# One pool of seven PSUM banks dealt by a table, with a new order of work, in an attention and Fourier block

**Profiler page.** The page is one execution under the profiler, slowest core; times in us unless marked ns, Lnnn a source line. Parts: engine busy times, 40 slices in busy tenths (PEclk is TensorE's granted clock), DMA queues, the critical chain, the costliest instruction groups (busy, mean ns, idle before and its releaser), DMA issues.

```text
span 163.7 us, 4944 instructions; the slowest of 8 cores (161.8 to 163.7 us)
## 1 busy us (share of the span) xinstructions
PE 148.4 (91%) x2052; PEld 102.0 (62%) x2052; DVE 120.4 (74%) x202; ACT 105.0 (64%) x241; POOL 70.4 (43%) x95
## 2 busy tenths in 40 slices
PE   6883299986999999999999999999999999999982
PEld 6742296656666766656666665676756667676660
DVE  2748996989889999999999999998999922102011
ACT  3022073437987647866887777896698985896730
POOL 7302002992385829998609500950194003920000
PEclk9999758997899999999999999999999999999997
DMA  4899997000000000000000000001000000001000
GB/s 119 198 285 283 314 292 182 24 2 4 0 4 4 0 2 4 0 8 4 1 5 0 0 6 6 0 4 35 5 0 4 0 6 32 4 4 34 4 0 32
DMA packets 6438, 7.82 MB, mean 48 GB/s; under 512 B 912, under 2 KB 5648, under 8 KB 6416
## 3 DMA queue, kind: packets, MB, share of 16 engines
q1 hardware_dynamic: 6416, 7.51, 16.4%
HBM read 6.92 MB, written 0.52 MB: 45 GB/s over the span
## 4 chain that ended last, share of the span: by engine, by line
PE 72%; DVE 17%; DMA 5%; issue 2%; SPq 1%; ACT 1%; DVEq 0%; ACTq 0%
PE psO L814 20%; PE psS L798 18%; PE psA L782 12%; DVE pmax L596 6%; DMA x_sb<-x_keys 5%; PE psA L867 3%; PE psA L859 2%; PE psA L829 2%; PE psS L754 2%; PE psS L766 2%; PE psS L767 1%; PE psA L785 1%; PE psS L755 1%; PE psA L848 1%; PE psA L838 1%
## 5 line engine op out<-in xcount | busy, mean ns | idle before, releaser
L596 DVE TENSOR_REDUCE pmax<-psA 128x2 f32<-128x1024 f32 (+1 forms) x64 | 70.5, 1150 | 2.9 <-PE psA L782 1.7
L798 PE MATMUL psS<-q_st,k_st 64*128 64x512 f32 (+3 forms) x160 | 42.1, 427 | 0.1
L461 ACT ACTIVATE prob<-psS 128x512 f32<-128x512 f32 (+3 forms) x72 | 36.2, 560 | 7.1 <-PE psS L798 6.6
L782 PE MATMUL psA<-k_st,q_st 64*128 64x512 f32 (+3 forms) x160 | 36.1, 429 | 0.1
L461 ACT ACTIVATE x_sb<-psS 128x512 f32<-128x512 f32 (+3 forms) x48 | 22.9, 535 | 6.4 <-PE psS L798 6.1
L798 PEld LDWEIGHTS psS<-q_st,k_st 64*128 64x128 f32 x160 | 20.0, 185 | 10.3 <-issue 2.8
L385 POOL TENSOR_SCALAR x_sb<-x_sb 128x256 f32<-128x256 f32 x12 | 10.2, 848 | 32.3 <-ACT x_sb L461 32.3
L782 PEld LDWEIGHTS psA<-k_st,q_st 64*128 64x128 f32 x160 | 16.6, 192 | 7.6 <-issue 2.4
L461 ACT ACTIVATE turns<-psS 128x512 f32<-128x512 f32 (+3 forms) x40 | 17.4, 486 | 3.1 <-PE psS L798 2.7
L814 PE MATMUL psO<-prob,v_sb 128*17 128x128 f32 (+3 forms) x576 | 19.2, 265 | 0.0
L814 PEld LDWEIGHTS psO<-prob,v_sb 128*17 128x17 f32 x576 | 12.8, 97 | 6.0 <-issue 4.2
(11 more groups left out here) (93 smaller groups left out, 242.4 us busy)
## 6 DMA issues: line engine op xcount, KB each, us to landing
turns<-rope SPq DMA_DIRECT2D x4, 512.0 KB, 10.6
x_sb<-x_keys SPq DMA_DIRECT2D x3, 512.0 KB, 9.4
w<-w_freq SPq DMA_DIRECT2D x1, 516.0 KB, 10.9
x_sb<-x_keys SPq DMA_DIRECT2D x2, 256.0 KB, 3.9
dft_sb<-dft SPq DMA_DIRECT2D x1, 512.0 KB, 11.4
xo<-x_own SPq DMA_DIRECT2D x1, 512.0 KB, 14.6
out_rows<-xo SPq DMA_DIRECT2D x4, 128.0 KB, 1.7
wq_sb<-wq SPq DMA_DIRECT2D x1, 256.0 KB, 5.1
```

The costliest lines, as they stand in the source:

```text
L461: nc.scalar.activation(prob_slot(g)[:, h, 0:w], bank[:, 0:w], ACT.Exp).then_inc(S["s_free"], 1)
L596: nc.vector.reduce_max(flat[:, :, at], psA[:, two:two + 2, 0:w], AX.X).then_inc(S["a_free"], 1)
L782: last = mm(psA[:, two + h, at:at + w], q_st[half(h), p, b * CT + t, :, :].rearrange("j r q -> j (r q)"), k_st[half(h), p, first:first + w ...
L798: mm(bank[:, 0:R * w], k_st[half(h), p, t * P:(t + 1) * P], q_st[half(h), p, b * CT + s0 // QT:(b + 1) * CT, :, :].rearrange("j t r q -> j ...
```

**Old kernel.**

| | before |
|---|---|
| time, median of 3 runs | 164.58 us (164.46 to 165.02) |
| the profiled execution, its own time | 165.55 us |
| its span on the slowest core (core 0) | 163.7 us |
| spans of the 8 cores | 161.8 to 163.7 us |
| TensorE matmuls busy | 148.4 us, 91% |
| VectorE busy | 120.4 us, 74% |
| ScalarE busy | 105.0 us, 64% |
| GpSimd busy | 70.4 us, 43% |
| chain that ended last | TensorE 72%, VectorE 17%, DMA 5% |
| mean granted TensorE clock, core 0 | 0.963 of full speed |

**Task.**

```python
xn = _layernorm(x, axis=-1)                       # x: 2 x 2048 x 256
x = x + _L0_attn_ref(xn, wq, wk, wv, wo) + _L0_ffn_ref(xn, w_freq_real, w_freq_imag, bias)
...
    q, k = _apply_rope(q, cos, sin), _apply_rope(k, cos, sin)
    scores = jnp.einsum('bshd,bthd->bhst', q, k) * scale
    scores = jnp.where(causal[None, None, :, :], scores, jnp.float32(-jnp.inf))
    attn = jax.nn.softmax(scores, axis=-1)
    out = jnp.einsum('bhst,bthd->bshd', attn, v).reshape(Bx, Sx, Dx) @ wo
...
    y = jnp.real(jnp.fft.ifft(jnp.einsum('bnd,do->bno', jnp.fft.fft(x, axis=-1), w), axis=-1)) + bias
```

**Modification.** The two rings become one set of seven banks; the string BANKS deals a bank to each job (two to an a job), in the order of PLAN, and a job on TensorE waits for the engines that read the earlier users of its banks. PLAN is a new order. High parts (H) and low parts (L) are jobs of their own rather than tied to the rotation. The Fourier products and the outputs take one bank each. A job of four dummy products (w) is defined; PLAN has none of it, and the 18 dummy products at the start stay.

```diff
-    RING = 3
+    SHARED = 7
+    WARM_AGAIN = 4
...
-        "SrNXSttrNkuRmmXmSmtStraNkXuaaXFvttkstRauvtmmmmRaabbkbaabsvmbbapTambambbaabbuaabbpmvsRdbbappbbababbbe"
-        "pbbababbbMpppababmmsapaebbappabpbbapabbpabbbpabbbapbbapasmmbabppebabbappbbapbbapbbabpbbapbbabapbabbd"
-        "seabbappbbapbbappabbabpbbabpabbpbbababbppbabbapbbapbabbeesbabbapppbbappabbbappbabbpbbababbppbabbpeeb"
-        "abbappbbabpbabbpbbabapbbbppsepbbbeebbbpppbbbppbbeebbbppbbepbbbpppbbbeebbbppbbppbbbpppbbbppbbepppeeee"
+        "SrNXttSkrRLuNmmmmXtSSarNataukXRaTsXavtttHkLRFtbbbbammmmkaabHsbbpabpaapuabLapabRbmbbmmabamsHdbbabLbba"
+        "pbaavbbbbppbbaammsapbbapbbappabbMbppababbppabbbpebbabbapabadesmpabbauabbppbbameaabbppbbbabbbapbbapeb"
+        "abbaeesvababbppabbbpppababbppbabbeepaabbppbabbppabbbappbabbaebbpabbaevsababbppabbbppbbabbppabbbbepab"
+        "babppbabbapbbabpbabbappabbbbbpppeesbbbbbbbpppppbbbbbbppppbbebbbbbbeebbbbbbpppppbbbbbbppppbbbbbbepppp"
+        "pppeeee"
+    )
+    BANKS = (
+        "0123456012345601623460152652653420165342563401205612301456234012563425346012562534012560341256034560"
+        "1234560145236401562340125634120345603412563401256030146235014652346012453603612034560123450164235640"
+        "1234506231064512306145062301456231260346501263450126345601234015623401562013456203415620561234015620"
+        "3412560134205612340563124056321405632140563214056321045632104563210456"
     )
...
+            "H": [("high", c) for c in HI_ACT],
+            "L": [("low", c) for c in range(NC)],
+            "w": [("warm", k) for k in range(PLAN.count("w"))],
...
+        digits = [int(k) for k in BANKS]
+        bank_of, before, user = {}, {}, {}
+
+        def take(job, n):
+            bank_of[job] = [digits.pop(0) for _ in range(n)]
+            before[job] = [user[k] for k in bank_of[job] if k in user]
+            for k in bank_of[job]:
+                user[k] = job
+
         for letter in PLAN:
             job = jobs[letter].pop(0)
             kind = job[0]
-            if letter in "tkuvmabpsed":
+            if letter in "tkuvmabpsedw":
                 pe.append(job)
+            if kind == "mix":
+                take(("out", LAST), 1)
+            elif letter in "tkuvmbsed" and job != ("out", LAST):
+                take(job, 1)
+            elif letter == "a":
+                take(job, PAIRS)
...
-            if letter in "rT" or letter == "R" and job[1] in HI_ACT:
+            if letter in "rTH":
                 act.append(job)
-            if letter == "R" and job[1] in LO_POOL:
-                pool.append(job)
+            if letter == "L":
+                (pool if job[1] in LO_POOL else dve).append(job)
...
-        psA = pb("psA", [P, 4, CH], fp32)
-        psS = pb("psS", [P, RING, CH], fp32)
+        ps = pb("ps", [P, SHARED, CH], fp32)
...
-        def s_bank(job):
-            return psS[:, S_AT[job] % RING, :]
-
-        def a_slot(job):
-            return 2 * (A_AT[job] % 2)
+        def bank_at(job):
+            return ps[:, BANK[job][0], :]
+
+        def both_banks(job):
+            first, second = sorted(BANK[job])
+            return ps[:, first:second + 1:second - first, :]

...
-                    if job[1] not in LO_POOL:
-                        low_parts(job[1])
+                elif job[0] == "low":
+                    low_parts(job[1])
...
+            def free_banks(job):
+
+                copied = [S_AT[k] for k in BEFORE[job] if k in S_AT]
+                if copied:
+                    pe.wait_ge(S["s_free"], max(copied) + 1)
+                taken = [A_AT[k] for k in BEFORE[job] if k in A_AT]
+                if taken:
+                    pe.wait_ge(S["a_free"], max(taken) + 1)
+
             def free_bank(job):
-                at = S_AT[job]
-                if at >= RING:
-                    pe.wait_ge(S["s_free"], at - RING + 1)
-                return s_bank(job)
-
-            def free_slot(job):
-                at = A_AT[job]
-                if at >= 2:
-                    pe.wait_ge(S["a_free"], at - 1)
-                return a_slot(job)
+                free_banks(job)
+                return bank_at(job)

...
-                two = free_slot(job)
+                free_banks(job)
+                two = both_banks(job)
                 for t, first, w, at in a_pieces(b)[i]:
                     own = first == b * CH
                     for h in range(2):
-                        last = mm(psA[:, two + h, at:at + w], q_st[half(h), p, b * CT + t, :, :].rearrange("j r q -> j (r q)"), k_st[half(h), p, first:first + w], start=True, stop=not own)
...
             def dft_first(job):
                 pe.wait_ge(S["folded"], 4)
-                two = free_slot(job)
+                bank = free_bank(job)
                 for c in range(KC):
                     for f in range(2):
                         for d in range(KC):
-                            last = mm(psA[:, two + c, 0:D], wf[:, f, d, c * P:(c + 1) * P], dft_sb[:, f, d, :],
+                            last = mm(bank[:, c * D:(c + 1) * D], wf[:, f, d, c * P:(c + 1) * P], dft_sb[:, f, d, :],
                                       start=(f == 0 and d == 0), stop=(f == 1 and d == KC - 1))
                 last.then_inc(S["a_full"], 1)

...
-            def mix_rows(b, two):
+                return mm(bank[:, 0:D], o_nT[:, step_at(b, p), :], wo_sb[:, p, :], start=False, stop=(p != first_pair(b)))
+
+            def mix_rows(b):

                 pe.wait_ge(S["a_free"], A_AT["d2",] + 1)
                 pe.wait_ge(S["wo_in"], 16)
                 pe.wait_ge(S["own_copied"], b + 1)
+                bank = free_bank(("out", b))
                 for c in range(KC):
-                    mm(psA[:, two, 0:D], own_T[:, c, b * QB:(b + 1) * QB], m_sb[:, c, :], start=(c == 0), stop=False)
-                add_pair(b, first_pair(b), two)
-
-            def mix_last(job):
-
-                pe.wait_ge(S["a_free"], A_AT["out", LAST] - 1)
-                mix_rows(LAST, a_slot(("out", LAST)))
+                    mm(bank[:, 0:D], own_T[:, c, b * QB:(b + 1) * QB], m_sb[:, c, :], start=(c == 0), stop=False)
+                add_pair(b, first_pair(b), bank)

             def project_out(job):
                 b = job[1]
-                two = free_slot(job)
                 if b != LAST:
-                    mix_rows(b, two)
-                add_pair(b, 1 - first_pair(b), two).then_inc(S["a_full"], 1)
-
+                    mix_rows(b)
+                add_pair(b, 1 - first_pair(b), bank_at(job)).then_inc(S["a_full"], 1)
+
+            def warm_again():
+
+                pe.wait_ge(S["dve_made"], 2)
+                for _ in range(WARM_AGAIN):
+                    mm(psO[:, 2 * QB:2 * QB + P], ident[:, :], ident[:, :], start=True, stop=True)

             pe.wait_ge(S["ident_ready"], 2)
             for _ in range(WARM):
-                mm(psA[:, 3, 0:P], ident[:, :], ident[:, :], start=True, stop=True)
+                mm(ps[:, SHARED - 1, 0:P], ident[:, :], ident[:, :], start=True, stop=True)
```

More of the change, by code:

```diff
@@ L68, in attention_fourier_block @@
     REGION = (0, 2, 1, 3)
-    FULL_COL = (0, 1, 3, 1)
+    FULL_COL = (0, 3, 1, 1)
     STEP_ORDER = ((0, 0), (1, 0), (0, 1), (1, 1), (0, 2), (1, 2), (0, 3), (1, 3))
@@ L170, in decode @@
                 sp.append(job)
-        assert not any(jobs.values())
-        return pe, act, dve, pool, sp, s_at, a_at
-    PE_ORDER, ACT_ORDER, DVE_ORDER, POOL_ORDER, SP_ORDER, S_AT, A_AT = decode()
+        assert not any(jobs.values()) and not digits
+        return pe, act, dve, pool, sp, s_at, a_at, bank_of, before
+    PE_ORDER, ACT_ORDER, DVE_ORDER, POOL_ORDER, SP_ORDER, S_AT, A_AT, BANK, BEFORE = decode()
     MASKS = [job[1] for job in POOL_ORDER if job[0] == "mask"]
@@ L399, in _ @@
                     residual()
-                elif job[0] == "rope":
+                elif job[0] == "low":
                     low_parts(job[1])
@@ L514, in _ @@
                     roots(job[1])
-                elif job[0] == "rope":
+                elif job[0] == "high":
                     high_parts(job[1])
@@ L586, in reduce @@
                 piece = a_pieces(b)[i]
-                two = a_slot(job)
+                two = both_banks(job)
                 flat = pmax[:, n, :, :, :].rearrange("p h t f -> p h (t f)")
@@ L591, in reduce @@
                     to = flat[:, :, 7:11]
-                    nc.vector.reduce_max(to, psA[:, two:two + 2, :].rearrange("p h (k s) -> p h k s", k=CT), AX.X).then_inc(S["a_free"], 1)
+                    nc.vector.reduce_max(to, two.rearrange("p h (k s) -> p h k s", k=CT), AX.X).then_inc(S["a_free"], 1)
                     return
@@ L595, in reduce @@
                 at = 8 * REGION[t] + (FULL_COL[REGION[t]] + first // CH if first < b * CH else 0)
-                nc.vector.reduce_max(flat[:, :, at], psA[:, two:two + 2, 0:w], AX.X).then_inc(S["a_free"], 1)
+                nc.vector.reduce_max(flat[:, :, at], two[:, :, 0:w], AX.X).then_inc(S["a_free"], 1)
```

(47 more changed lines are left out.)

**Predicted.** From about 74 us TensorE was taken to bound the kernel, with VectorE nearly full until about 125 us. Savings of 1.4 (start), 1.3 (value-product entries) and 1.5 us (bank waits) made 4.2 us less: 160.4 us, between 157.0 and 164.6.

**Effect.** The edit saved 3.4% of the run time.

The changed kernel takes 159.07 us (median of 4 runs, 158.58 to 159.37) against 164.64 us of the kernel before (median of 4, 164.46 to 165.02): ratio 0.966, 95% interval 0.963 to 0.969, or 5.6 us less. The span of the slowest core goes from 163.7 to 157.3 us.

A forecast was written before the change was run, and what follows sets the result against it.

The forecast's parts named there:

- the start: Ahead of the first spread products: rotating chunk 0 before chunk 1's root and Newton steps brings them 1.4 us earlier.
- the spacing of TensorE's jobs: Later in the kernel: value products gathered into 40 runs in place of 51, for 1.3 us less.
- the ring's limits: After the last maxima: three banks in turn hold score tiles back; seven banks remove six or seven waits, 1.5 us.
- The same fall of the granted clock: After the early idle time, still some 4 us with no dummy job planned: the clock was expected to fall as before.
- Fewer entries into value products: Later in the kernel: 11 fewer runs of value products, each entry about 0.12 us beyond its work, give 1.3 us.
- the reading of 0.66 us against 0.44: After the last maxima: 0.22 us more for some pairs of score products, taken as a wait for one of three banks.
- The term of the entries: Later in the kernel: 40 runs of value products in place of 51, about 0.12 us each, 1.3 us less.
- the term of the banks: After the last maxima: seven banks remove six or seven waits of 0.22 us between score products, 1.5 us less.
- the tail term: After the last maxima: six or seven waits for one of three banks vanish with seven banks, 1.5 us less.
- The way to a slower time that the prediction named: In the middle: five extra waits of one 1.15 us maximum give about 166 us; chance of slower 0.15.

**Why the prediction was right, and which step failed.**

The change shortens the kernel mainly behind the last maxima, where TensorE no longer turns so often between score products and value products and leaves fewer score products without a partner. Putting short runs back there, with head and pool of the changed kernel kept, cost 3.8 us of the 5.6 (163.26 us, ratio 0.989 against 0.966). Long runs put behind the old head brought 2.7 us (162.95 us) in one order; in another they brought nothing (166.18 us), as TensorE waited 1.72 us there for ScalarE to copy a step's sums, and three cores ran at half the clock for a while behind that wait. Cutting 8.57 us of ScalarE's work out of the short-run tail moved that tail by 0.10 us, so ScalarE's pace is not the cause. Nor are more banks by themselves: the old order on seven banks took 176.84 us, and its stretch behind the last maxima 29.13 us against 29.53. The new order on the two rings took 189.12 us, so the order paid only with the seven banks and their table.

Point by point:

- That only the start, the spacing of TensorE's jobs and the ring's limits could win held: between 100 and 120 us VectorE was busy 18.90 us before and 18.52 after. Behind the last maxima the time fell from 29.53 to 24.68 us, ahead of them by 1.54. The last maxima end at 131 us in the kernel before, not at about 125 as the prediction read.
- The start was priced at 1.4 us. The first spread product came 1.2 us earlier (medians of 8 cores, 18.74 to 17.56 us), so the size was about right. What it was worth to the whole is not isolated: the kernel with the new head and short runs in its tail kept 1.1%, some 1.8 us, and that holds the clock of the next point, four fewer runs of value products and other work moved over the last maxima as well.
- "The same fall of the granted clock" was half right. Both kernels fall to half speed, 1.2 GHz, after the idle time ahead of the first spread products. But the kernel before fell a second time: its eight cores show 0.83 to 0.95 of full speed between 30 and 40 us and 0.88 to 1.00 between 40 and 50, with an idle time of 1.94 us ahead of chunk 1's spread. After, that idle time is 0.23 us and all eight cores stay at 2.4 GHz from 25 us to 50. An estimate from these rows: the second fall cost each core at most 1.7 to 1.8 us of TensorE's time at full speed. What it cost the kernel was not isolated.
- Fewer entries into value products were priced at 0.12 us each, 1.3 us for 11. The value side of that price stands: 64 products take 1.87 us and 32 take 1.00, so a run costs some 0.12 us beyond its work. The side of the scores was left out: runs of two, three, six and seven take 0.44, 0.66, 0.89 and 1.11 us, which fits 0.22 us per run and 0.22 us per pair begun.
- The step that failed is the reading of 0.66 us against 0.44, both taken for pairs of score products, as a wait for one of three banks, with six or seven such waits to be had for 1.5 us. The 0.66 us are a run of three: the row of the chain lists two products, but TensorE's timeline of the kernel before (x3 at 151.19 us) and PLAN show three. With seven banks a run of three still takes 0.66 us, and seven banks under the old order took 0.40 us off the tail. The products of a pair's two heads use 64 rows of the array each and run side by side: in the trace of the kernel after they start in pairs, the two of a pair within 0.02 us. So a third has no partner, while three more beside it cost 0.23 us. Before, a ring of three banks held runs to three.
- The term of the entries and the term of the banks together were 2.8 us, and grouping the tail was worth 3.8 us by the kernel with short runs put back, 4.30 us of the tail itself. An estimate from the row times: 39 score products in eleven runs of three and three of two take 8.6 us; in one run of seven, five of six and one of two they take 6.0. Seven fewer runs of value units give 0.8 more, 3.4 us in all. The rest is mostly two waits for banks, 0.45 and 0.37 us, that the kernel with short runs put back has and the changed kernel has not.
- So it is in part luck that 160.4 us came near 159.07: the waits of the tail term were not there, and the unpaired products and the turns on the score side, which had no term, gave more than it.
- The way to a slower time that the prediction named was a score tile for ScalarE waiting for a bank that VectorE has not read. In the changed kernel such a wait took 0.7 us. The old order on seven banks, at 176.84 us, shows more of the opposite: scores for VectorE waited 4.1 us, mostly for jobs of ScalarE.

The Trainium skill, TensorEngine Tiling (Array Packing), section Key Properties under Tiling Modes, says that a change of the tiling mode drains TensorE and that different tiles can load weights and multiply in parallel. The trace agrees with both: 0.12 us per run of value units beyond its work, and six score products in 0.89 us where two take 0.44.

**What to carry to other kernels.**

Where an engine alternates between two shapes of products, price the alternation from starts, not from busy time: measure runs of two, three, six and seven, and see how the time grows (0.44, 0.66, 0.89 and 1.11 us here: an odd product costs as much as a pair). Long runs need buffers to hold them, and the order must keep the other engines' own jobs (a copy that frees the accumulator) at the end of a run; six in a row with such a copy in the middle gained nothing (166.18 us) where the same sixes around it gained 2.7 us. And count a run's products in the order of the program, as a row of the chain can leave one out. Buffers and order are one change here: seven banks under the old order, with one table, were 7% slower, and the new order on the old rings was 14% slower.

**What was not expected of the hardware.**

TensorE's busy share is 91% of the span in both kernels, so the turns between shapes and the unpaired products, some 3.4 us by the estimate above, do not show as idle time: they count as busy time, which fell from 148.4 to 142.6 us, and the distance between starts tells what each run costs. And an engine that is busy 20.19 of 24 us, ScalarE in the tail of short runs, could lose 8.57 us of work without the tail shortening by more than 0.10 us.
